# The last pair of a fused group-norm and banded-attention kernel: v behind the scores, outputs of the pair before it in a free buffer half, and the last results stored in pieces

## The chip, the cores and the metric

One Trainium2 chip; the kernel runs on 8 of its cores, all of which execute the same program on their own share of the rows. The metric is the time on the device of the slowest core, in microseconds (us). A profile of one execution on the slowest core comes with it: "core 4" in what follows, unless another is named.

## The reference

Input x is (2, 128, 256, 256): two images of 128 rows (T) with 256 positions (F) and 256 channels (C). Over each image a group norm without weights (32 groups of 8 channels); then, for each row, attention with 4 heads of 64 over the 256 positions, in which a position sees only those within 16 of it; then an output projection, and x is added:

```python
qkv = _gn(x).reshape(B * T, F, C) @ w_in.T + b_in
q, k, v = heads(qkv)                    # 4 heads of 64
scores = einsum('bhid,bhjd->bhij', q, k) / sqrt(64)
scores = where(abs(i - j) <= 16, scores, -inf)
out = einsum('bhij,bhjd->bhid', softmax(scores), v)
y = out @ w_out.T + b_out
return x + y
```

All data is float32.

## The kernel before

Each core owns 32 rows of one image and reads the image's other 96 rows for the statistics. In the first 110 us or so it loads everything, sums the group statistics on VectorE, ScalarE and TensorE, and keeps its own rows turned (channels on partitions) in x_raw. Then it works through its rows in 16 pairs (TOGETHER is 2, PAIRS 16, LAST 15), which are processed as one ring of 512 tokens. Nothing of the change lies before the last pair.

Every engine has its own queue, an order written out by hand, with semaphores between them. For pair t:

- ScalarE (x_high) and POOL (x_low) split the centred pair into a high and a low float32r part in xT[:, t % 2]: xT has two halves, one for even and one for odd pairs. L614 to L771.
- TensorE (project_q, project_k, project_v) multiplies them with the split weights, three products of 512 columns for each of two k and two tiles: 12 products for q, 12 for k, 12 for v. The PSUM tile ring has four banks of 512: QV (two banks) takes q and later v, KS (two banks) takes k and later the scores.
- ScalarE copies q (keep_q, L649, into q_apart) and k (keep_k, L639, into k_sb) out of PSUM; v waits for q_kept, as it overwrites q's banks. VectorE's turn_v (L936) transposes v in blocks into v_sb and so frees QV.
- scores(t) on TensorE: 64 small products into KS. VectorE adds the mask and finds peaks (for the last pair row by row, L917 and L922, where the others have L901, L926, L907), ScalarE takes exponents (L669; for the last pair exponent(LAST, s), L661, eight blocks a row), VectorE divides (divide_exps: sum L965, reciprocal L967, product L969) and transposes prob into probT (L976, semaphore p_turned).
- weigh_pair(t) multiplies probT with v_sb into ps_o (128 products); for the last pair weigh_last(s) does one row of it (72 products), before into the ring's banks (last_weighed).
- o_high on ScalarE (L678, by rows L685) and o_low on VectorE (L942, by rows L947) split the result into oT, and project_out(t) multiplies oT with the split w_out: 24 products of 256 columns, 12 for each row, into ps_y[:, 0] and ps_y[:, 1]. VectorE's keep_y_row (L954) adds it to the residual in x_raw, which POOL's residual(t) (L755) has prepared as x + bias, and SP's store(t) writes 512 KB to DRAM. L347 is the line of every product of TensorE, a helper's.

In steady state these overlap over pairs: project_out runs two pairs behind, weigh_pair one pair behind. The order on TensorE at the end is

```python
            project_v(LAST)
            scores(LAST)
            weigh_pair(LAST - 1)
            project_out(LAST - 2)

            pe.wait_ge(s_masked, PAIRS)
            keep_warm(WARM_LAST, ring[:, KS.start])
            pe.wait_ge(v_turned, PAIRS)
            weigh_last(0, TOGETHER, True)
            project_out(LAST - 1)
            weigh_last(1, TOGETHER, True)
            for s in range(TOGETHER):
                project_out(LAST, (s,))
```

keep_warm issues products (here 3) whose result nobody reads.

Of the kernel before, what the change touches and what calls it, by code (L numbers as in the profile page):

```python
# [30 lines left out]
WARM_LAST = 3  # L31
# [18 lines left out]
def banded_attention(nc, x_own, x_rest, w_in_t, w_out_t, b_in_c, b_out_r, mask_d, unit_d, mine_d, out):  # L50
# [50 lines left out]
    with ExitStack() as ctx:  # L101
# [174 lines left out]
        def last_weighed(s):  # L276

            return ring[:, bank_set(s), 0:SEQ]
# [17 lines left out]
        def _(sp):  # L296
# [35 lines left out]
            for t in range(PAIRS):  # L332
                load_residual(t)
                if t >= 2:
                    store(t - 2)
            store(LAST - 1)
            for u in range(TOGETHER):
                sp.wait_ge(y_kept, TOGETHER * LAST + u + 1)
                rows = slice(TT // 2 * u, TT // 2 * (u + 1))
                sp.dma_start(out_pairs[:, LAST, rows], residual_of(LAST)[:, rows]).then_inc(y_out, 16)  # L340

            sp.wait_ge(y_out, 16 * (PAIRS + 1))

        @block.tensor
        def _(pe):
# [140 lines left out]
            def scores(t):  # L486


# [36 lines left out]
            def weigh_last(part, parts, done):  # L525

                first, end = (len(ROW_BLOCKS) * n // parts for n in (part, part + 1))
                pe.wait_ge(p_turned, TOGETHER * LAST + ROW_BLOCKS[end - 1][0] + 1)
                for s, m, h in ROW_BLOCKS[first:end]:
# [10 lines left out]
            def project_out(t, rows=(0, 1)):  # L540
# [3 lines left out]
                pe.wait_ge(olo_made, t + 1 if t < LAST else LAST + rows[0] + 1)  # L544
                for u in rows:
# [48 lines left out]
        def _(act):  # L594
# [78 lines left out]
            def o_high(t):  # L673
                act.wait_ge(o_done, t + 1)
                if t >= 1:

                    act.wait_ge(y_done, TOGETHER * t)
                act.activation(oT[:, 0], ps_o[:], ACT.Identity).then_inc(ohi_made, 1)  # L678

            def o_high_row(t, s):  # L680
                act.wait_ge(o_done, t + s + 1)

                act.wait_ge(y_done, TOGETHER * (t - 1) + s + 1)
# [120 lines left out]
        def _(dve):  # L804
# [135 lines left out]
            def o_low(t):  # L940
                dve.wait_ge(ohi_made, t + 1)
                dve.tensor_tensor(oT[:, 1], ps_o[:], oT[:, 0].bitcast(F32), ALU.subtract).then_inc(olo_made, 1)  # L942
# [120 lines left out]
```

## Time and profile before

| | us |
|---|---|
| median of 3 runs (lowest to highest) | 382.61 (382.28 to 384.14) |
| the profiled execution | 382.68 |
| its span, first to last instruction of core 4, the slowest | 381.1 |
| span of the other cores | 378.9 to 380.7 |
| TensorE busy | 295.1 (77%) |
| VectorE busy | 272.1 (71%) |
| ScalarE busy | 205.9 (54%) |
| POOL busy | 140.0 (37%) |

A busy share is of the whole span. The granted TensorE clock is 1.00 of full speed (2.4 GHz) from 122 us on in core 4's page and half of it between about 55 and 118 us, in the statistics.

### The profile page before, as it was taken

What the parts mean: (1) busy time and instruction counts of PE and PEld (TensorE: products, weight loads), DVE (VectorE), ACT (ScalarE), POOL (GpSimd) and SP (SyncE); (2) the same over time, 40 slices, a digit from 0 to 9 for tenths busy, and PEclk for the clock granted to TensorE, in tenths of its full rate; (3) what the DMA queues carried; (4) which work ended last, traced back from release to release, by engine and by line L of the source; (5) the groups of instructions that cost most, each with busy time, mean ns of one, the idle gap of its engine ahead of it and who ended that gap; (6) DMA issues with size and microseconds to landing.
All of it is one profiled execution on the core that took longest, in us unless ns stands there. A gap on an engine that the chain in (4) does not pass through costs nothing.

```text
span 381.1 us, 10788 instructions; the slowest of 8 cores (378.9 to 381.1 us)
## 1 busy us (share of the span) xinstructions
PE 295.1 (77%) x4260; PEld 250.8 (66%) x4260; DVE 272.1 (71%) x523; ACT 205.9 (54%) x442; POOL 140.0 (37%) x104
## 2 busy tenths in 40 slices
PE   0076631111069998999999999999999999999985
PEld 0064431111058786988889888898898988889885
DVE  0196758565997589687686876878768677697784
ACT  0099999755986456273462643626436264361450
POOL 1000010000013997628357283572744728430002
PEclk9999985555557999999999999999999999999999
DMA  7999999999970310215043140331413404123004
GB/s 193 309 340 357 329 341 347 334 348 332 260 227 14 100 58 2 64 49 112 18 96 82 33 113 27 87 81 35 112 35 79 103 14 113 44 72 109 7 28 140
DMA packets 25298, 52.80 MB, mean 139 GB/s; under 512 B 1056, under 2 KB 22048, under 8 KB 24480
## 3 DMA queue, kind: packets, MB, share of 16 engines
q1 hardware_dynamic: 25248, 52.12, 45.3%
q8 instruction: 34, 0.56, 0.6%
q14 instruction: 16, 0.13, 0.1%
HBM read 43.72 MB, written 8.39 MB: 137 GB/s over the span
## 4 chain that ended last, share of the span: by engine, by line
PE 62%; DMA 12%; issue 11%; ACT 8%; DVE 5%; POOLq 1%; SPq 0%; DVEq 0%; ACTq 0%
PE ring L347 41%; PE ps_y L347 12%; PE ps_o L347 8%; DMA stat_ring<-in_x_rest 7%; DMA mine<-in_mine 4%; ACT ring L614 4%; ACT x_raw L598 2%; ACT q_apart L649 2%; PE ring L364 1%; DVE score L907 1%; DVE x_raw L954 1%; DVE peak L926 1%; POOLq L101 1%; DVE score L901 1%; ACT prob L661 0%
## 5 line engine op out<-in xcount | busy, mean ns | idle before, releaser
L347 PE MATMUL ring<-xT,w_hi 128*128 128x512 f32 x384 | 122.5, 403 | 3.1 <-ACT q_apart L649 1.9
L811 DVE BATCH_NORM_STATS2 lane_stat<-stat_ring 128x6 f32<-128x256 f32 (+1 forms) x236 | 70.8, 378 | 41.6 <-DMA stat_ring<-in_x_own 21.4
L347 PEld LDWEIGHTS ring<-xT,w_hi 128*128 128x128 f32 x384 | 70.0, 188 | 24.3 <-issue 8.2
L347 PE MATMUL ring<-xT,w_lo 128*128 128x512 f32 x192 | 74.9, 396 | 0.0
L768 POOL TENSOR_TENSOR xT<-x_centred,xT 128x1024 fp32r<-128x1024 f32 x15 | 36.0, 2397 | 82.8 <-ACT xT L624 82.1
L678 ACT ACTIVATE oT<-ps_o 128x1024 fp32r<-128x1024 f32 x15 | 15.4, 1029 | 83.2 <-PE ps_o L347 81.8
L764 POOL TENSOR_SCALAR x_centred<-x_raw,neg_mean 128x512 f32<-128x512 f32 x30 | 54.8, 1836 | 6.2 <-DVE xT L875 6.2
L755 POOL TENSOR_TENSOR x_raw<-x_raw,b_out 128x1024 f32<-128x1024 f32 x16 | 38.3, 2396 | 36.0 <-DVE probT L976 32.6
L614 ACT ACTIVATE ring<-stat_ring,minus_first 128x256 f32<-128x256 f32 (+1 forms) x104 | 44.9, 431 | 12.2 <-DMA stat_ring<-in_x_rest 12.0
L347 PE MATMUL ps_y<-wo_hi,oT 128*128 128x256 f32 x256 | 49.1, 283 | 0.9 <-DVE x_raw L954 0.9
L649 ACT ACTIVATE q_apart<-ring,bq 64x512 f32<-64x512 f32 x62 | 42.2, 681 | 4.0 <-PE ring L347 3.2
L364 PE MATMUL ring<-unit,stat_ring 128*128 128x128 f32 x128 | 20.6, 295 | 27.6 <-DMA mine<-in_mine 20.0
L347 PEld LDWEIGHTS ps_y<-wo_hi,oT 128*128 128x128 f32 x256 | 40.7, 189 | 2.0 <-issue 1.2
L347 PEld LDWEIGHTS ring<-xT,w_lo 128*128 128x128 f32 x192 | 36.1, 188 | 8.4
L347 PE MATMUL ps_o<-lane_sum,share_one 128*128 128x16 f32 (+2 forms) x16 | 4.5, 359 | 47.2 <-ACT ring L614 47.2
L778 POOL TENSOR_TENSOR lane_moved<-lane_stat,first_mean 128x48 f32<-128x48 f32 (+3 forms) x9 | 2.6, 287 | 103.6 <-DVE lane_stat L811 54.0
L624 ACT ACTIVATE xT<-x_raw,neg_mean 128x512 fp32r<-128x512 f32 x32 | 21.4, 717 | 28.4 <-PE ring L347 28.4
L364 PEld LDWEIGHTS ring<-unit,stat_ring 128*128 128x128 f32 x128 | 15.0, 151 | 33.0 <-issue 33.0
L347 PE MATMUL ps_y<-wo_lo,oT 128*128 128x256 f32 x128 | 36.2, 283 | 0.0
L347 PEld LDWEIGHTS ps_o<-lane_sum,share_one 128*128 128x128 f32 x16 | 4.1, 317 | 48.4 <-issue 48.4
L347 PE MATMUL ring<-k_sb,q_apart 128*64 128x64 f32 x1024 | 33.4, 224 | 0.0
L347 PEld LDWEIGHTS ring<-k_sb,q_apart 128*64 128x64 f32 x1024 | 31.2, 138 | 2.9 <-issue 1.1
(79 smaller groups left out, 444.5 us busy)
## 6 DMA issues: line engine op xcount, KB each, us to landing
stat_ring<-in_x_rest SPq DMA_DIRECT2D x5, 4096.0 KB, 24.7
stat_ring<-in_x_own SPq DMA_DIRECT2D x2, 4096.0 KB, 22.5
x_raw<-in_x_own SPq DMA_DIRECT2D x16, 512.0 KB, 6.2
out<-x_raw SPq DMA_DIRECT2D x15, 512.0 KB
stat_ring<-in_x_rest SPq DMA_DIRECT2D x1, 2048.0 KB, 23.0
stat_ring<-in_x_rest SPq DMA_DIRECT2D x2, 1024.0 KB, 15.8
w_in<-in_w_in_t SPq DMA_DIRECT2D x1, 768.0 KB, 10.8
mask<-in_mask SPq DMA_DIRECT2D x1, 512.0 KB, 7.8
```

What stands on the lines that cost most here:

```text
L101: with ExitStack() as ctx:
L347: return pe.matmul(o, l, r, start=start, stop=stop)
L364: last = pe.transpose(ring[:, done % (2 * KH), P * j:P * (j + 1)], slot(piece)[:, TT * pair + j, P * k:P * (k + 1)], unit[:])
L598: act.activation(x_raw[:, n // KH, n % KH].rearrange("c (p j) -> c j p", j=TT), ring[:, n % (2 * KH)].rearrange("c (j p) -> c j p", j=TT), ...
L614: act.activation(ring[:, done % (2 * KH), 0:UNITS[u] * GS].rearrange("p (j c) -> p j c", c=GS), slot(piece)[:, :, first:first + GS], funct ...
L624: last = act.activation(xT[:, t % 2, 0, k, HALO:HALO + RING], x_raw[:, t, k], ACT.Identity, bias=neg_mean[:, k:k + 1])
L649: last = act.activation(q_apart[lanes, m, :, e], ring[lanes, QV.start + m].rearrange("p (a b) -> p a b", b=QB), ACT.Identity, bias=bq[lane ...
L678: act.activation(oT[:, 0], ps_o[:], ACT.Identity).then_inc(ohi_made, 1)
L755: pool.tensor_tensor(residual_of(t), residual_of(t), b_out[:].unsqueeze(1).broadcast_to([P, TT, C]), ALU.add).then_inc(res_made, 1)
L764: last = pool.tensor_scalar(x_centred[:, k], x_raw[:, t, k], neg_mean[:, k:k + 1], None, ALU.add)
L768: pool.tensor_tensor(xT[:, h, 1, :, tokens], x_centred[:], xT[:, h, 0, :, tokens].bitcast(F32), ALU.subtract).then_inc(xlo_made, 1)
L811: last = dve.bn_stats(lane_stat[:, u, g].rearrange("p e s -> p (e s)"), slot(piece)[:, :, first:first + GS])
```

## The change

It concerns the last two pairs only:

1. TensorE: project_v(LAST) moves from ahead of scores(LAST) to behind project_out(LAST - 2). project_out(LAST - 1) moves from between the two weigh_last to ahead of both. keep_warm there is dropped. scores(LAST) now names its wait for q_kept.
2. Buffers: pair 14's split outputs (heads_out) go into xT[:, 0], the half that pair 15 doesn't use, and no longer into oT; its projection (projected) goes into the QV banks once v is turned, no longer into ps_y. The last pair's second row is weighed into ps_o, its first into the two KS banks; of its last row's projection the second half of the columns goes into bank KS.start.
3. VectorE: turn_v(LAST) moves behind the first row's division and row 0 of pair 13; o_low of pair 14 stands between the reciprocal and the product of the first row; row 1 of pair 13 moves behind the second row's transpose; the last row's addition is made in two halves of 256 columns (keep_y_half).
4. POOL: the last residual waits for last_peak where it waited for p_turned.
5. SP: the stores of pairs 13 and 14 go out by rows (256 KB each), the last row in two pieces of 128 KB.

```diff
-WARM_LAST = 3
...
         def last_weighed(s):
 
-            return ring[:, bank_set(s), 0:SEQ]
+            return (ring[:, KS], ps_o)[s][:, :, 0:SEQ]
+
+        def heads_out(t):
...
+            return xT[:, 0, :, :, HALO:HALO + RING] if t == LAST - 1 else oT[:]
+
+        def projected(t, u, n):
...
+            if t == LAST - 1:
+                bank = ring[:, QV.start + u]
+            elif (t, u, n) == (LAST, 1, 1):
+                bank = ring[:, KS.start]
+            else:
+                bank = ps_y[:, u]
+            return bank[:, C * n:C * (n + 1)]
+
+        def projected_row(t, u):
+            return (ring if t == LAST - 1 else ps_y)[:, u]
...
-                if t >= 2:
+                if 2 <= t < LAST:
                     store(t - 2)
...
+            for t in (LAST - 2, LAST - 1, LAST):
+                for u in range(TOGETHER if t < LAST else 1):
+                    sp.wait_ge(y_kept, TOGETHER * t + u + 1)
+                    row = slice(TT // 2 * u, TT // 2 * (u + 1))
+                    sp.dma_start(out_pairs[:, t, row], residual_of(t)[:, row]).then_inc(y_out, 16)
+            for n in range(TT // 2):
+                row = slice(TT // 2 + n, TT // 2 + n + 1)
+                sp.wait_ge(y_kept, TOGETHER * LAST + n + 2)
+                sp.dma_start(out_pairs[:, LAST, row], residual_of(LAST)[:, row]).then_inc(y_out, 16)
...
+                if t == LAST:
+
+                    pe.wait_ge(q_kept, KH * (t + 1))
                 pe.wait_ge(k_kept, KH * (t + 1))
...
+                heads = heads_out(t)
+                if t == LAST - 1:
+
+                    pe.wait_ge(v_turned, PAIRS)
                 for u in rows:
-                    if t >= 1:
+                    if t == LAST:
+
+                        pe.wait_ge(y_kept, TOGETHER * (LAST - 2) + u + 1)
+                    elif 1 <= t < LAST - 1:
...
-                            last = three(ps_y[:, u, C * n:C * (n + 1)],
-                                         oT[:, 0, k, cols], oT[:, 1, k, cols],
+                            last = three(projected(t, u, n),
+                                         heads[:, 0, k, cols], heads[:, 1, k, cols],
                                          wo_hi[:, k], wo_lo[:, k], k)
+                        if (t, u, n) == (LAST, TOGETHER - 1, 0):
+                            last.then_inc(y_done, 1)
...
-            project_v(LAST)
             scores(LAST)
             weigh_pair(LAST - 1)
             project_out(LAST - 2)
+            project_v(LAST)
+            project_out(LAST - 1)
 
             pe.wait_ge(s_masked, PAIRS)
-            keep_warm(WARM_LAST, ring[:, KS.start])
-            pe.wait_ge(v_turned, PAIRS)
             weigh_last(0, TOGETHER, True)
-            project_out(LAST - 1)
             weigh_last(1, TOGETHER, True)
...
-                    pool.wait_ge(p_turned, TOGETHER * (t + 1))
+                    pool.wait_ge(last_peak, TOGETHER)
...
+            def keep_y_half(n):
+                dve.wait_ge(y_done, TOGETHER * LAST + TOGETHER + n)
+                y = x_raw[:, LAST, 1, C * n:C * (n + 1)]
+                dve.tensor_tensor(y, projected(LAST, 1, n), y, ALU.add).then_inc(y_kept, 1)
...
-                turn_v(t)
                 if t == LAST:
                     mask_and_peak_by_rows(t)
-                    divide_exps(t, 0)
-                    o_low(t - 1)
-                    keep_y(t - 2)
+                    divide_exps(t, 0, between=lambda: o_low(LAST - 1))
+                    keep_y_row(t - 2, 0)
+                    turn_v(t)
                     divide_exps(t, 1)
+                    keep_y_row(t - 2, 1)
                     o_low_row(t, 0)
                     keep_y_row(t - 1, 0)
                     o_low_row(t, 1)
                     keep_y_row(t - 1, 1)
-                    keep_y(t)
+                    keep_y_row(t, 0)
+                    for n in range(2):
+                        keep_y_half(n)
                     break
+                turn_v(t)
```

divide_exps calls its argument between() behind the reciprocal; o_high and o_low use heads_out, keep_y_row uses projected_row. Line numbers of the changed kernel are higher by 22 to 42 (L347 becomes L369).

TensorE behind k of the last pair, before: v (ring from xT, waits q_kept), then the scores (ring from k_sb), then pair 14's weighing (ps_o).

```order
L347 MATMUL ring<-xT,w_hi 128x512 [waits q_kept]
L347 MATMUL ring<-xT,w_hi 128x512
L347 MATMUL ring<-xT,w_lo 128x512
L347 MATMUL ring<-xT,w_hi 128x512 x2
L347 MATMUL ring<-xT,w_lo 128x512
L347 MATMUL ring<-xT,w_hi 128x512 x2
L347 MATMUL ring<-xT,w_lo 128x512
L347 MATMUL ring<-xT,w_hi 128x512 x2
L347 MATMUL ring<-xT,w_lo 128x512
L347 MATMUL ring<-k_sb,q_apart 64x64 [waits k_kept]
L347 MATMUL ring<-k_sb,q_apart 64x64 x31
L347 MATMUL ps_o<-probT,v_sb 64x64 [waits olo_made,p_turned]
```

With the change:

```order
L369 MATMUL ring<-xT,w_lo 128x512
L369 MATMUL ring<-k_sb,q_apart 64x64 [waits q_kept,k_kept]
L369 MATMUL ring<-k_sb,q_apart 64x64 x31
L369 MATMUL ps_o<-probT,v_sb 64x64 [waits olo_made,p_turned]
L369 MATMUL ps_o<-probT,v_sb 64x64 x35
```

The scores follow k at once; their wait for k_kept, once behind 12 products of v, stands right behind k.

TensorE from the end of pair 13's projection (ps_y), before: filler, the first row's weighing (ring from probT), then pair 14's projection.

```order
L347 MATMUL ps_y<-wo_lo,oT 128x256
L347 MATMUL ps_y<-wo_hi,oT 128x256
L347 MATMUL ring<-wo_hi 128x512 [waits s_masked]
L347 MATMUL ring<-wo_hi 128x512 x2
L347 MATMUL ring<-probT,v_sb 64x32 [waits v_turned,p_turned]
L347 MATMUL ring<-probT,v_sb 64x32 x3
L347 MATMUL ring<-probT,v_sb 64x64 x12
L347 MATMUL ring<-probT,v_sb 64x32 x4
L347 MATMUL ring<-probT,v_sb 64x64 x16
L347 MATMUL ps_y<-wo_hi,oT 128x256 [waits olo_made,y_kept]
```

With the change, from the end of v on:

```order
L369 MATMUL ring<-xT,w_hi 128x512 x2
L369 MATMUL ring<-xT,w_lo 128x512
L369 MATMUL ring<-wo_hi,xT 128x256 [waits olo_made,v_turned]
L369 MATMUL ring<-wo_lo,xT 128x256
L369 MATMUL ring<-wo_hi,xT 128x256 x2
```

Pair 14's projection (ring from xT) follows v and waits for v_turned, ahead of both weighings, with no filler.

VectorE from the first row's sum (total) on, before:

```order
L965 TENSOR_REDUCE total<-prob 128x8 [waits exp_done]
L967 RECIPROCAL total<-total 128x8 [waits total_made]
L969 TENSOR_TENSOR prob<-prob,total 128x512 [waits total_inverted]
L976 STREAM_TRANSPOSE probT<-prob 128x512 [waits p_made,o_done]
L942 TENSOR_TENSOR oT<-ps_o,oT 128x1024 [waits ohi_made]
L954 TENSOR_TENSOR x_raw<-ps_y,x_raw 128x512 [waits res_made,y_done] x2
L965 TENSOR_REDUCE total<-prob 128x8 [waits exp_done]
L967 RECIPROCAL total<-total 128x8 [waits total_made]
L969 TENSOR_TENSOR prob<-prob,total 128x512 [waits total_inverted]
L976 STREAM_TRANSPOSE probT<-prob 128x512 [waits p_made,o_done]
```

With the change:

```order
L1004 TENSOR_REDUCE total<-prob 128x8 [waits exp_done]
L1006 RECIPROCAL total<-total 128x8 [waits total_made]
L976 TENSOR_TENSOR xT<-ps_o,xT 128x2x512 [waits ohi_made]
L1011 TENSOR_TENSOR prob<-prob,total 128x512 [waits total_inverted]
L1018 STREAM_TRANSPOSE probT<-prob 128x512 [waits p_made,o_done]
L988 TENSOR_TENSOR x_raw<-ps_y,x_raw 128x512 [waits res_made,y_done]
L969 STREAM_TRANSPOSE v_sb<-ring 128x2x16x32 [waits v_done,o_done]
L1004 TENSOR_REDUCE total<-prob 128x8 [waits exp_done]
L1006 RECIPROCAL total<-total 128x8 [waits total_made]
L1011 TENSOR_TENSOR prob<-prob,total 128x512 [waits total_inverted]
L1018 STREAM_TRANSPOSE probT<-prob 128x512 [waits p_made,o_done]
L988 TENSOR_TENSOR x_raw<-ps_y,x_raw 128x512 [waits res_made,y_done]
```

o_low of pair 14 (into xT) has moved ahead of the product, row 0 of pair 13 (x_raw from ps_y) is alone, and v's transpose (v_sb), which was ahead of the masks, stands between the rows' divisions.

## Rows read from the trace of the kernel before

**Rows 1.** Chain of waits on the page: span share by engine.

```profile
PE 62%; DMA 12%; issue 11%; ACT 8%; DVE 5%; POOLq 1%; SPq 0%; DVEq 0%; ACTq 0%
```

**Rows 2.** Windows: length, PE, PEld, DVE, ACT, POOL busy, PEclk, DMA share, GB/s.

```profile
358.78:362.82 4.04, 4.04 (x194) 3.90 (x193) 2.92 (x4) 0.14 (x1) 0.00 (x0) 1.00 0.02 4
362.82:365.79 2.97, 2.97 (x30) 2.97 (x25) 1.86 (x4) 1.90 (x8) 0.00 (x0) 1.00 0.00 0
365.79:377.87 12.08, 9.99 (x197) 8.80 (x195) 8.98 (x15) 4.14 (x11) 2.37 (x1) 1.00 0.22 72
```

**Rows 3.** Timeline, 355 to 364 us: start, length, operation, [idle before, releaser].

```profile
355.69 1.27 ACT L639 ACTIVATE k_sb<-ring,b_in 128x512 f32<-128x512 f32 x2
...
355.81 0.70 PE L347 MATMUL ring<-xT,w_hi 128*128 128x512 f32 x2
...
359.03 1.25 DVE L936 STREAM_TRANSPOSE v_sb<-ring 128x1024 f32<-128x1024 f32 x1 [0.55 <-PE ring L347]
...
361.05 0.69 DVE L917 TENSOR_TENSOR score<-ring,mask 128x512 f32<-128x512 f32 x1 [0.77 <-PE ring L347]
...
362.68 2.04 ACT L661 ACTIVATE prob<-score,peak 128x64 f32<-128x64 f32 x8 [5.72 <-DVE peak L922]
...
363.23 0.69 DVE L922 TENSOR_REDUCE peak<-score 128x8 f32<-128x512 f32 x1
```

**Rows 4.** Timeline, core 4, 364.8 to 369.2 us.

```profile
364.82 0.69 DVE L965 TENSOR_REDUCE total<-prob 128x8 f32<-128x512 f32 x1 [0.90 <-ACT prob L661]
...
365.91 0.69 DVE L969 TENSOR_TENSOR prob<-prob,total 128x512 f32<-128x512 f32 x1
366.05 1.03 ACT L678 ACTIVATE oT<-ps_o 128x1024 fp32r<-128x1024 f32 x1 [1.33 <-PE ps_y L347]
366.78 0.71 DVE L976 STREAM_TRANSPOSE probT<-prob 128x512 f32<-128x512 f32 x1 [0.17 <-DVE prob L969]
...
367.41 1.19 DVE L942 TENSOR_TENSOR oT<-ps_o,oT 128x1024 fp32r<-128x1024 f32 x1
...
367.64 1.46 PE L347 MATMUL ring<-probT,v_sb 32*64 32x32 f32 x72 [0.99 <-DVE probT L976]
368.52 1.27 DVE L954 TENSOR_TENSOR x_raw<-ps_y,x_raw 128x512 f32<-128x512 f32 x2
```

**Rows 5.** Timeline, core 4, 372.5 us to the end.

```profile
372.51 1.28 PE L347 MATMUL ring<-probT,v_sb 32*64 32x32 f32 x72
...
373.96 0.60 ACT L685 ACTIVATE oT<-ring 128x512 fp32r<-128x512 f32 x1 [2.25 <-PE ring L347]
...
374.67 0.69 DVE L947 TENSOR_TENSOR oT<-ring,oT 128x512 fp32r<-128x512 f32 x1 [1.13 <-ACT oT L685]
...
376.10 0.36 PE L347 MATMUL ps_y<-wo_hi,oT 128*128 128x256 f32 x1 [0.69 <-DVE x_raw L954]
...
377.87 0.69 DVE L954 TENSOR_TENSOR x_raw<-ps_y,x_raw 128x512 f32<-128x512 f32 x1 [1.32 <-PE ps_y L347]
```

**Rows 6.** SP's last stores; windows: length, PEclk, DMA share, GB/s.

```profile
376.63 2.38 SPq L340 DMA_DIRECT2D out<-x_raw  x2
...
377.00:377.50 0.50, 1.00 1.02 344
...
379.00:379.50 0.50, 1.00 0.50 172
...
380.00:380.50 0.50, 1.00 0.64 211
```

**Rows 7.** Timeline, core 4, 337.5 to 340.6 us: POOL and VectorE side by side.

```profile
337.57 2.40 POOL L755 TENSOR_TENSOR x_raw<-x_raw,b_out 128x1024 f32<-128x1024 f32 x1 [3.37 <-DMA x_raw<-in_x_own]
...
338.69 1.84 DVE L969 TENSOR_TENSOR prob<-prob,total 128x512 f32<-128x512 f32 x1
```

**Rows 8.** TensorE at 1.2 GHz: timeline of core 4; a window of core 5.

```profile
114.86 4.29 PE L347 MATMUL ps_y<-wo_hi 128*128 128x512 f32 x10
...
378.50:379.00 0.50, 0.00 (x0) 0.00 (x0) 0.00 (x0) 0.00 (x0) 0.00 (x0) 0.77 0.89 305
```

More of the change, by code:

```diff
@@ L333, in _ @@
                 load_residual(t)
-                if t >= 2:
+                if 2 <= t < LAST:
                     store(t - 2)
[L336 to L342, printed above, removed]
+            for t in (LAST - 2, LAST - 1, LAST):
[7 more added lines that the diff above has]
+                sp.dma_start(out_pairs[:, LAST, row], residual_of(LAST)[:, row]).then_inc(y_out, 16)
+            sp.wait_ge(y_out, 16 * (LAST - 2 + 2 * TOGETHER + 1 + TT // 2))
         @block.tensor
@@ L528, in weigh_last @@
                 pe.wait_ge(p_turned, TOGETHER * LAST + ROW_BLOCKS[end - 1][0] + 1)
+                if part == 0:
+                    pe.wait_ge(v_turned, PAIRS)
                 for s, m, h in ROW_BLOCKS[first:end]:
@@ L544, in project_out @@
                 pe.wait_ge(olo_made, t + 1 if t < LAST else LAST + rows[0] + 1)
+                heads = heads_out(t)
+                if t == LAST - 1:
+                    pe.wait_ge(v_turned, PAIRS)
                 for u in rows:
-                    if t >= 1:
+                    if t == LAST:
+                        pe.wait_ge(y_kept, TOGETHER * (LAST - 2) + u + 1)
+                    elif 1 <= t < LAST - 1:
                         pe.wait_ge(y_kept, TOGETHER * (t - 1) + u + 1)
@@ L674, in o_high @@
                 act.wait_ge(o_done, t + 1)
-                if t >= 1:
+                if 1 <= t < LAST - 1:
                     act.wait_ge(y_done, TOGETHER * t)
-                act.activation(oT[:, 0], ps_o[:], ACT.Identity).then_inc(ohi_made, 1)
+                act.activation(heads_out(t)[:, 0], ps_o[:], ACT.Identity).then_inc(ohi_made, 1)
             def o_high_row(t, s):
                 act.wait_ge(o_done, t + s + 1)
-                act.wait_ge(y_done, TOGETHER * (t - 1) + s + 1)
+                if s == 0:
+                    act.wait_ge(y_done, TOGETHER * (LAST - 1))
                 part = slice(SEQ * s, SEQ * (s + 1))
@@ L941, in o_low @@
                 dve.wait_ge(ohi_made, t + 1)
-                dve.tensor_tensor(oT[:, 1], ps_o[:], oT[:, 0].bitcast(F32), ALU.subtract).then_inc(olo_made, 1)
+                heads = heads_out(t)
+                dve.tensor_tensor(heads[:, 1], ps_o[:], heads[:, 0].bitcast(F32), ALU.subtract).then_inc(olo_made, 1)
             def o_low_row(t, s):
@@ L953, in keep_y_row @@
                 y = x_raw[:, t, s]
-                dve.tensor_tensor(y, ps_y[:, s], y, ALU.add).then_inc(y_kept, 1)
+                dve.tensor_tensor(y, projected_row(t, s), y, ALU.add).then_inc(y_kept, 1)
+            def keep_y_half(n):
+                dve.wait_ge(y_done, TOGETHER * LAST + TOGETHER + n)
+                y = x_raw[:, LAST, 1, C * n:C * (n + 1)]
+                dve.tensor_tensor(y, projected(LAST, 1, n), y, ALU.add).then_inc(y_kept, 1)
             def keep_y(t):
@@ L958, in keep_y, with divide_exps @@
                     keep_y_row(t, s)
-            def divide_exps(t, s):
+            def divide_exps(t, s, between=None):
                 now = TOGETHER * t + s + 1
@@ L967, in divide_exps @@
                 dve.reciprocal(total[:, blocks], total[:, blocks]).then_inc(total_inverted, 1)
+                if between is not None:
+                    between()
                 dve.wait_ge(total_inverted, now)
```

## The prediction

> **What bounds the kernel now.** I read first the chain of waits by engine: TensorE carries 62% of the path that ended last, ScalarE 8%, VectorE 5% [rows 1]. The reader is to see that the path is TensorE's, and that a change elsewhere pays only where TensorE stands still for it. The diff touches nothing before the last pair, so I read only the stretch from 355.7 us on, by windows and by timeline. There TensorE is busy without a gap: v of the last pair from 355.81 to the scores at 358.78 (2.97 us), the scores with the weighing of pair 14 (4.04), the projection of pair 13 (2.97) [rows 2, 3]. Then it stands still: 0.99 us ahead of the last pair's first weighing, behind three filler products [rows 4], and 0.69 us ahead of the very last row's projection [rows 5]. Behind TensorE's last product come one VectorE addition and one store, and then the span ends.
>
> All times below are of core 4's trace, whose span is 381.1 us; the profiled execution took 382.68, so 1.58 lies around the span. The median of the runs shown, 382.61, is 0.07 below it, which I neglect. Half a per cent, about what a measurement of this kernel can tell from no change, is 1.9 us.
>
> **The change, part by part.** I carry the new tail forward in time, from the point where both orders are alike: the end of k's last product of pair 15, and ScalarE's two k_sb passes, which end at 355.69 + 1.27 = 356.96 [rows 3]. A hand-over from one engine to the next I take as 0.15 us, from the transpose that ends at 366.78 + 0.71 = 367.49 and TensorE's start at 367.64 [rows 4].
>
> *v leaves the place ahead of the scores.* The scores need k_sb, and v's 2.97 us covered that pass. Uncovered, they start at 356.96 + 0.15 = 357.11 and not at 358.78 [rows 2]: 1.67 us earlier, while TensorE now waits 1.3 us. Scores and weighing take 4.04, the projection of pair 13 takes 2.97, so v starts at 357.11 + 7.01 = 364.12. In the old place VectorE's transpose, at 359.03, came 3.22 behind v's start at 355.81 [rows 3]; now v can be turned at 367.34.
>
> *The mask, peak and exponent path* moves with the scores. Mask at 361.05 − 1.67 = 359.38, exponents at 361.01, ended after 2.04 at 363.05; VectorE's sum at 364.82 − 1.67 = 363.15 [rows 3, 4]. The pass behind sum and reciprocal comes 1.09 later (364.82 to 365.91), and there, at 364.24, now stands the moved o_low of pair 14. Its other condition is o_high, which now has xT's free half to write and need not wait for the projection of pair 13: ScalarE 363.05 + 1.03, and a hand-over, gives 364.23. So it costs no wait, only its place of 1.11 us ahead of the product of prob and total, which runs at 365.35. The transpose of prob comes 0.87 behind, at 366.22, and row 0 of pair 13 another 0.63 behind, at 366.85 [rows 4]. That pass costs 0.60 (two take 1.27, one 0.67), so v's transpose starts at 367.45, 0.11 after it could, takes 1.25, and ends at 368.70. What is queued behind it, the second row's division, needs 4 us and is finished before TensorE wants it, since a whole projection lies between.
>
> *The projection of pair 14 waits for v's transpose*, since its results go into the banks that v leaves. TensorE has no other work: from v's end (364.12 + 2.97) to 368.85 is the new wait, 1.76 us. The filler products, which covered part of the old one, are gone; on the path they cost nothing before, as the wait was there anyway. The projection takes 2.97 and ends at 371.82. Both weighings follow at once, as their probT halves are there. From a weighing's start to ScalarE's o_high is 1.45 (372.51 to 373.96), to o_low 0.71, and o_low takes 0.69 [rows 5]. With a hand-over the last pair's first row is projected from 371.82 + 1.45 + 0.71 + 0.69 + 0.15 = 374.82.
>
> *The last row waits for nothing*: its oT half is ready by then, and pair 14 no longer holds ps_y. Before, it stood 0.69 us for that [rows 5]. It starts half a projection later, 374.82 + 1.49 = 376.31, and VectorE's last addition comes 1.77 after that start, as from 376.10 to 377.87 [rows 5]: 378.08. It now has 256 columns. The nearest rows are 0.69 for 512 and 1.19 for 1024 [rows 4, 5], 0.50 for each 512 columns, so about 0.44: end at 378.52. Before it ended at 377.87 + 0.69 = 378.56. **Computing gains 0.04 us.**
>
> *The last store is half as large.* Before, SP issued the last 256 KB at the end of its 376.63 to 379.01 row; transfers had thinned to 172 GB/s by 379.0 to 379.5 and data still moved until about 380.3 [rows 6]. So the backlog was gone, and this store had its own full time. At 344 GB/s 256 KB take 0.76, 128 KB 0.38. The earlier pieces are issued 0.5 to 1.2 us apart (VectorE 375.3, 376.5, 377.3, 377.8 by the same steps), never more than 0.77 us of data at once, so they should be out of the way. **Gain 0.38 us**, between 0 (a fixed landing time) and 0.76.
>
> *POOL's last residual* waits for the last peak, ended at 363.23 + 0.69 − 1.67 = 362.25, not for the last transpose. It runs until 362.4 + 2.4 = 364.8, where VectorE has a sum, a reciprocal and a read of ps_o. I price it at 0. In this trace a product of prob and total that began while POOL was in such an addition took 1.84 us and not 0.69 [rows 7]; the next one stands at 365.35, clear of it by 0.55. The Trainium skill, page "SBUF — State Buffer", section "Who interferes with whom", has the mechanism: a VectorE instruction with two inputs in SBUF is blocked by a GpSimd instruction that reads SBUF, one with a single such input isn't. By that rule the late place before was harmless too, and the new one would hurt only if the order slipped.
>
> Sum: −0.04 − 0.38 = −0.42. 382.68 − 0.42 = 382.26, **382.3 us**.
>
> **The rivals.**
>
> *All that was removed shows as time.* Were nothing waited for after 357.11, the work would be 4.04 + 2.97 + 2.97 (v) + 2.97 + 2 × 1.28 (weighings) + 2.97 = 18.48, and the last product would end 2.20 us sooner than in my timing (375.59 against 374.82 + 2.97): 382.26 − 2.20 = 380.1. For it speaks that the products are the same, with filler gone. Against it speak v's transpose, 1.25 us of VectorE that nothing covers, and the first row's 1.45 + 0.71 + 0.69, which had a projection beside it before and now has only a weighing. Chance 0.07.
>
> *The clock falls in the new wait.* Place: TensorE's 1.76 us ahead of the projection of pair 14, with 1.3 us more shortly ahead and no filler. On core 5, whose last product ended at 376.8, the granted clock was 0.77 of full speed over 378.5 to 379.0, so it fell some 2 us after TensorE stopped [rows 8]. At 1.2 GHz ten products of 512 columns took 4.29 us, 0.43 each [rows 8]; at 2.4 GHz twelve take 2.97 to the next start, 0.25: a factor of 1.73. If the clock fell, both projections at 1.73 would cost 2 × 2.97 × 0.73 = 4.3, that is 386.6; with one only 384.4. It decides if the clock falls before 368.85. Against it: the wait is shorter than core 5's, and the clock stood at 1.00 from 365.79 to 377.87, over both idle times of now [rows 2]. The Trainium skill, page "TensorE: Matmul & The Clock Gate", section "Why this matters for your kernels", warns against idle gaps between bursts, as an idle array goes back to half rate; by it this would be the side to watch, and core 5's row agrees that idling lowers it. Chance 0.10, the one rival on the slower side.
>
> *POOL holds the product.* If POOL's addition begins 0.6 us later than I have it, VectorE's product loses up to 1.84 − 0.69 = 1.15, v's transpose and all behind it as much: 383.4. Chance 0.06.
>
> *The change does not shorten the end*: five small stores pile up, or a store's landing is fixed. Then 382.26 + 0.38 = 382.6. Chance 0.09.
>
> **How the numbers follow.** The forecast has 0.68; the predicted time is its own, 382.3. Its own bounds are the store (0 to −0.76) and some ten hand-overs known to about 0.05 each; with the third and fourth rival the range is 381.2 to 383.6. It leaves out the first and the second rival, 0.17. Faster by over 0.5% (below 380.7) is the first rival and a little of the forecast's edge, 0.08. Slower by over 0.5% is the clock, 0.10, less its mild forms: 0.09. The same, 0.83.
>
> **What would show it.** In the changed profile: TensorE idle of 1.3 us ahead of the scores, ended by ScalarE's k_sb; about 1.8 ahead of the ring products that read xT as heads, ended by VectorE's v_sb transpose; about 0.4 behind the two weighings, ended by VectorE's oT; none ahead of the last row. VectorE's last addition about 0.44 us long, ending where it did before, give or take 0.3; span end about 2.1 behind it, where 2.5 stood. Granted clock 1.00 throughout. Wrong would be: an idle time ahead of the pair 14 projection above 2.3 or below 1.3, a product of prob and total near 1.8 us, a clock below 1.00 ahead of the last product, or a last store that lands as late as before.

## The result, and the profile after

| | before | after |
|---|---|---|
| median of 22 runs each, us | 382.77 | 383.54 |
| ratio of the times, 95% interval | | 1.0019 [1.0012, 1.0027] |
| span of the slowest core in the profiled execution | 381.1 (core 4) | 381.5 (core 1) |

So the change costs 0.8 us, by its interval 0.5 to 1.0: slower, though by less than half a per cent. The range held it; the forecast, 0.4 us faster, did not come. One of the 22 runs after took 410.81 us, in a slower state of the chip, and is left out of the ratio.

First the path. Its shares are those of before: TensorE 63% where [rows 1] has 62, ScalarE 9, VectorE 4. Then TensorE in the tail, on core 1, the slowest (timeline: start, length, operation, [idle before, releaser]):

```profile
356.42 2.08 PE L369 MATMUL ring<-k_sb,q_apart 128*64 128x64 f32 x64 [1.19 <-ACT k_sb L671]
358.43 1.04 PE L369 MATMUL ps_o<-probT,v_sb 32*64 32x64 f32 x54
360.19 1.37 PE L369 MATMUL ps_o<-probT,v_sb 32*64 32x64 f32 x74 [0.72 <-issue]
361.50 0.39 PE L369 MATMUL ps_y<-wo_hi,oT 128*128 128x256 f32 x1
...
364.48 0.63 PE L369 MATMUL ring<-xT,w_hi 128*128 128x512 f32 x2
...
369.02 0.36 PE L369 MATMUL ring<-wo_hi,xT 128*128 128x256 f32 x1 [1.57 <-DVE v_sb L969]
...
372.02 1.28 PE L369 MATMUL ring<-probT,v_sb 32*64 32x32 f32 x72
373.12 1.50 PE L369 MATMUL ps_o<-probT,v_sb 32*64 32x32 f32 x72
375.13 0.36 PE L369 MATMUL ps_y<-wo_hi,oT 128*128 128x256 f32 x1 [0.51 <-DVE oT L981]
```

And the other engines beside it, same core:

```profile
355.01 1.27 ACT L671 ACTIVATE k_sb<-ring,b_in 128x512 f32<-128x512 f32 x2
...
361.75 2.41 POOL L788 TENSOR_TENSOR x_raw<-x_raw,b_out 128x1024 f32<-128x1024 f32 x1 [21.81 <-DVE peak L955]
...
364.49 0.68 DVE L1011 TENSOR_TENSOR prob<-prob,total 128x512 f32<-128x512 f32 x1
...
367.62 1.25 DVE L969 STREAM_TRANSPOSE v_sb<-ring 128x1024 f32<-128x1024 f32 x1 [0.99 <-PE ring L369]
...
373.48 0.60 ACT L718 ACTIVATE oT<-ring 128x512 fp32r<-128x512 f32 x1 [8.32 <-PE ring L369]
374.18 0.69 DVE L981 TENSOR_TENSOR oT<-ring,oT 128x512 fp32r<-128x512 f32 x1 [2.17 <-ACT oT L718]
...
378.34 0.42 DVE L993 TENSOR_TENSOR x_raw<-ring,x_raw 128x256 f32<-128x256 f32 x1 [0.29 <-PE ring L369]
```

One thing here nothing in the prediction answers to: pair 14's weighing is cut in two. Behind 54 of its 128 products TensorE stands for 0.72 us, a stall, and the releaser is "issue": the profile shows no semaphore and no other engine that it waited for. Before, these products ran in one piece, 4.04 us with the scores [rows 2]; here it is 361.50 − 356.42 = 5.08.

Measured from the start of the two k_sb passes, which I call zero:

| | forecast | after, core 1 | before |
|---|---|---|---|
| scores start | +1.42 | +1.41 | +3.09 |
| projection of pair 13 starts | +5.46 | +6.49 | +7.13 |
| v starts | +8.43 | +9.47 | +0.12 |
| projection of pair 14 starts | +13.16 | +14.01 | |
| first row's projection starts | +19.13 | +20.12 | |
| last addition ends | +22.83 | +23.75 | +22.87 |

The last addition's end is the same on all eight cores before (22.87 to 22.89). After, it goes with the stall, core by core: 0.17 us of stall and +23.19; 0.45 and +23.44; 0.72 and +23.73 to +23.75 (five cores); 1.00 and +23.99. That is about one us for one, with some 0.3 us on top that the idle time doesn't show: on core 1 a stall of 0.72 lengthens scores and weighing by 1.04.

Over the eight cores of one profiled execution each: the last addition ends 0.80 later in the mean (23.67 against 22.87), the span ends 2.74 behind it where 2.90 stood, and zero itself comes at 353.99 where it was at 354.42. The last of these has nothing to do with the change (nothing ahead of it is touched) and shows by how much two single profiles differ: by half of the effect looked for.

### The profile page after: what moved, and what is told of

The parts are those of the page before. It is cut to its first block, busy times and chain, and to the rows that moved or that the text cites. A ratio compares the mean times of both kernels' runs of the same rounds, so it can differ in the third digit from the quotient of the medians.

```text
span 381.5 us, 10787 instructions; the slowest of 8 cores (379.6 to 381.5 us)
## 1 busy us (share of the span) xinstructions
PE 294.0 (77%) x4257; PEld 250.3 (66%) x4257; DVE 273.7 (72%) x524; ACT 205.2 (54%) x442; POOL 140.1 (37%) x104
## 4 chain that ended last, share of the span: by engine, by line
PE 63%; DMA 12%; issue 11%; ACT 9%; DVE 4%; SPq 0%; ACTq 0%; DVEq 0%
PE ring L369 41%; PE ps_y L369 13%; PE ps_o L369 8%; DMA stat_ring<-in_x_rest 7%; DMA mine<-in_mine 5%; ACT ring L646 4%; ACT q_apart L681 2%; ACT x_raw L630 2%; PE ring L386 1%; DVE score L940 1%; DVE peak L959 1%; DVE score L934 1%; DVE v_sb L969 1%; ACT prob L701 0%; DVE q_apart L923 0%
## 5 line engine op out<-in xcount | busy, mean ns | idle before, releaser
L369 PE MATMUL ring<-xT,w_hi 128*128 128x512 f32 x384 | 122.4, 403 | 3.0 <-ACT q_apart L681 2.2
L369 PEld LDWEIGHTS ring<-xT,w_hi 128*128 128x128 f32 x384 | 70.0, 188 | 23.9 <-issue 7.8
L369 PE MATMUL ring<-xT,w_lo 128*128 128x512 f32 x192 | 74.9, 396 | 0.0
L710 ACT ACTIVATE oT<-ps_o 128x1024 fp32r<-128x1024 f32 x14 | 14.4, 1028 | 83.3 <-PE ps_o L369 83.3
L369 PE MATMUL ps_y<-wo_hi,oT 128*128 128x256 f32 x236 | 45.0, 282 | 0.5 <-DVE oT L981 0.5
L386 PE MATMUL ring<-unit,stat_ring 128*128 128x128 f32 x128 | 20.8, 298 | 28.9 <-DMA mine<-in_mine 21.5
L369 PEld LDWEIGHTS ring<-xT,w_lo 128*128 128x128 f32 x192 | 36.1, 188 | 8.4
L369 PE MATMUL ps_o<-lane_sum,share_one 128*128 128x16 f32 (+2 forms) x16 | 4.5, 359 | 45.2 <-ACT ring L646 45.2
L369 PEld LDWEIGHTS ps_y<-wo_hi,oT 128*128 128x128 f32 x236 | 37.5, 189 | 1.3 <-issue 0.6
L369 PEld LDWEIGHTS ps_o<-lane_sum,share_one 128*128 128x128 f32 x16 | 4.1, 316 | 46.4 <-issue 46.4
L369 PE MATMUL ps_o<-probT,v_sb 32*64 32x64 f32 (+1 forms) x1992 | 33.2, 219 | 1.4 <-issue 0.7
L369 PE MATMUL ring<-k_sb,q_apart 128*64 128x64 f32 x1024 | 33.4, 223 | 1.2 <-ACT k_sb L671 1.2
L369 PEld LDWEIGHTS ring<-k_sb,q_apart 128*64 128x64 f32 x1024 | 31.2, 138 | 4.1 <-issue 2.3
```

What stands on the lines that cost most here:

```text
L369: return pe.matmul(o, l, r, start=start, stop=stop)
L386: last = pe.transpose(ring[:, done % (2 * KH), P * j:P * (j + 1)], slot(piece)[:, TT * pair + j, P * k:P * (k + 1)], unit[:])
L710: act.activation(heads_out(t)[:, 0], ps_o[:], ACT.Identity).then_inc(ohi_made, 1)
```

## The experiments

The theory at this point: a block of TensorE's instructions comes too late, and the change put fast instructions where it is needed. Rivals: an operand of product 54 is late; or the small stores, POOL's early residual, or v's new wait carry the loss.

A count helps to follow them. Each MATMUL record has a weight load beside it, and the scores' 32 products have 64 records each of both: so a float32 product is four instructions, a product of the split parts or of a weighing two, a wait one. On the page of after, TensorE has 4257 matmuls and as many loads, 8514 and some 230 waits, and a DMA queue of kind "instruction" moved 34 packets of 0.56 MB in all: 16 KB a packet, and 257 instructions a packet, which I take as blocks of 256. That the queue is TensorE's is inferred from this agreement. Counted so, product 54 of after's last weighing stands at place 188 modulo 256 of the stream.

**Everything behind the start shifted by 65 instructions.** 32 small products and a wait early in the statistics:

```diff
+                if piece == OWN_PIECES + 2:
+                    pe.wait_ge(wo_high_made, 1)
+                    for _ in range(32):
+                        mm(ps_warm[:, 0:64], wo_hi[:, 0, 0:P], wo_hi[:, 0, 0:64])
```

> The change, with 32 products of 64 columns added to TensorE's stream in the statistics stage, where it idles; they only move the place of everything behind them in the stream, by about 64 instructions (each product is a weight load and a matmul). Theory A (code supply: the stall of 0.2 to 1.0 us behind product 54 of pair 14's weighing, on all 8 cores, is the end of a block of instructions that was asked for too late): the stall leaves product 54, it moves to about product 22 or goes away, and the time falls to 382.6 to 382.9, ratio 0.999 to 1.001 against the kernel before. Theory B (the stall belongs to the work itself, to the idle time ahead of the scores or to a data wait, wherever the code lies): it stays behind product 54 at about 0.7 us, and the time stays at 383.5.

Measured: 395.03 us, ratio 1.0294 [1.0274, 1.0315]. In the last pair nothing stalls any more, and from the scores' start to the end of the last addition it takes 21.28 us, where after has 22.34 and the forecast had 378.52 − 357.11 = 21.41. But the ordinary pairs, which mostly took 15.66 us each, now mostly take 16.0 to 16.8 (one 19.8), and the timeline of one shows why (core 4):

```profile
305.00 2.08 PE L369 MATMUL ring<-k_sb,q_apart 128*64 128x64 f32 x64
307.02 1.96 PE L369 MATMUL ps_o<-probT,v_sb 32*64 32x64 f32 x114
309.40 0.45 PE L369 MATMUL ps_o<-probT,v_sb 32*64 32x64 f32 x14 [0.43 <-issue]
```

and the list of waits, same core (engine and tile, releaser: us in total, times, longest):

```profile
PE ps_o L369 <- issue: 9.6, 14, 1.4
```

The cut is now behind product 114, fourteen times on this core, up to 1.4 us (on core 5 once 2.5). It stands behind product 119 in the early pairs and 113 in the last of the fourteen, as each pair is 513 instructions long and so starts one place later. This weighing starts at place 216, and 216 + 2 × 114 is 188 modulo 256 again. So the stall belongs to a place in the stream, no operand does this, and 65 instructions far ahead cost 11 us, many times what the change could win or lose. The expected 382.6 to 382.9 us was missed for that reason. And the forecast's chain from the scores to the end holds where nothing stalls: 21.28 against 21.41.

**The same on the kernel before**, 116 such products, so that its last scores start at the same place as after's (207 against 206).

> The kernel before, with 116 such products in the statistics stage, which puts its scores and weighing of the last pairs where the change has them relative to blocks of 256 instructions (24 instructions back, as v no longer lies ahead of them). Theory A in its plain form (the position alone decides): an idle time put down to issue appears within the weighing of pair 14, near product 54, perhaps of other pairs too, 0.2 to 1.0 us each, and the time rises by 0.4 us or more. Theory A with a condition (the block is late only because TensorE's stream also stood at the wait for k_sb, so that it was asked for late): no such idle time, 382.8. Theory B: no such idle time, 382.8.

Measured: 384.17, ratio 1.0018 [1.0006, 1.0029]. No stall, the last addition at +22.87. The small loss arises earlier, as far as one profile of each can tell: the first o_high comes at 144.2 to 146.1 on the eight cores and not at 142.5 to 144.4. So the place alone does not make the stall. In this kernel v's slow products lie ahead of the last pair's scores, in after they don't.

**v back ahead of the scores**, its transpose back ahead of the masks; all else of the change kept:

```diff
+            project_v(LAST)
             scores(LAST)
             weigh_pair(LAST - 1)
             project_out(LAST - 2)
-            project_v(LAST)
             project_out(LAST - 1)
```

> The change with one part undone: v of the last pair ahead of its scores again, on TensorE and on VectorE; everything else stays (pair 14's outputs in xT's half, its projection ahead of both weighings in v's banks, the rest). Theory C (moving v is a loss in itself: pair 14's projection then hangs on v's transpose): scores at 3.09 us behind the first k_sb pass, pair 14's projection waits for o_low only and starts at 367.25 in the time of the trace of before against 368.85 in the forecast and 369.7 measured, no stall in the weighing, last addition ends at 377.2, so 381.4 us, ratio about 0.996. Rival D (the earlier scores are what carries the change): 1.0 us or more slower than the change, 384.5.

Measured: 382.72, ratio **0.9975 [0.9964, 0.9986]**, 0.9 us faster than before. TensorE and VectorE on core 7, the slowest:

```profile
367.36 0.36 PE L369 MATMUL ring<-wo_hi,xT 128*128 128x256 f32 x1 [1.26 <-DVE xT L976]
...
370.35 1.28 PE L369 MATMUL ring<-probT,v_sb 32*64 32x32 f32 x72
...
371.88 1.47 PE L369 MATMUL ps_o<-probT,v_sb 32*64 32x32 f32 x72 [0.26 <-DVE probT L1018]
...
376.88 0.42 DVE L993 TENSOR_TENSOR x_raw<-ring,x_raw 128x256 f32<-128x256 f32 x1 [0.29 <-PE ring L369]
```

The last addition ends at about +21.3 on five cores (21.28 to 21.61 over all), 1.5 ahead of before in the mean. The waits are 1.26 and 0.26, on some cores a third of 0.30, where after has 1.19, 0.72, 1.57 and 0.51. So all the rest of the change, the freed buffers and the two projections side by side above all, is worth about 1.5 us at the last addition, and moving v gives all of that away and more, 2.3 us in the mean: it uncovers the k_sb pass and v's own transpose, and brings the stall. By the forecast's +22.83 the waits alone would have used up the 1.5, and the stall adds the other 0.8. Of the 1.5 the median of the times shows 0.9.

**The stores as before**: pairs 13 and 14 whole, the last row in one piece of 256 KB.

```diff
-            for t in (LAST - 2, LAST - 1, LAST):
...
+            store(LAST - 1)
+            for u in range(TOGETHER):
+                sp.wait_ge(y_kept, TOGETHER * LAST + 2 * u + 1)
```

> The change with SP's stores as before: pairs 13 and 14 as 512 KB each, the last pair as two of 256 KB; the two half additions stay. If the smaller last store ends sooner as forecast (0.38), this is 383.8 to 384.0, ratio 0.0005 to 0.001 above the change's 1.0019, and from the end of the last addition to the end of the span it takes 0.2 to 0.4 us longer. If landing is fixed: no difference from the change, 383.5.

Measured: 384.91, ratio 1.0037 [1.0023, 1.0052]; the same stalls, 0.45 to 1.00. From the last addition to the span's end it takes 2.96 in the mean (2.73 to 3.67), where after has 2.74. That points to a gain of 0.2 from the small stores, and the ratio is above the change's 1.0019 with intervals that overlap; but the run with 4 fillers below, with exactly after's stores, has 2.98. It is not resolved; that the small stores lose, as one rival had it, is not seen.

**A shift of 28 instructions and a wait**: 14 early products where the first had 32.

> The change with 14 added products in the statistics stage, which put 29 instructions ahead of everything behind them (28 and a wait). Counted from the built program, with two instructions for a product of fp32r or a transpose, four for one of float32 and one for a wait, the stalls of the change (behind product 54 of pair 14's weighing) and of the run with 32 products (behind products 119 to 114 of the weighings of the pairs) all lie at instruction 188 modulo 256. With 14 products that place falls behind product 9 of the ordinary weighings, with the next one 16 instructions past the end of the weighing, and near product 39 of the last one. Theory A' (TensorE stalls where a block boundary comes too soon behind the request for the block: two boundaries within one quick run of scores and weighing, or one boundary late in a run that follows a hold): no stall in the ordinary pairs; in the last weighing the stall is gone or under 0.3 us; from the scores' start to the end of the last addition 21.3 us as with 32 products, not 22.3; time 382.4 to 382.9, ratio 0.998 to 1.000. Theory B (0.7 us of stall belongs to the hold ahead of the scores, whatever the position): stall of 0.7 us stays, ratio 1.002.

Measured: 399.02, ratio 1.0428 [1.0407, 1.045], the worst of all. What was expected of the ordinary pairs failed. They stall, just past their weighing, in q's products:

```profile
306.10 2.09 PE L369 MATMUL ps_o<-probT,v_sb 32*64 32x64 f32 x128
310.56 0.63 PE L369 MATMUL ring<-xT,w_hi 128*128 128x512 f32 x2 [1.48 <-issue]
...
375.23 0.80 PE L369 MATMUL ps_o<-probT,v_sb 32*64 32x64 f32 x39
376.64 1.51 PE L369 MATMUL ps_o<-probT,v_sb 32*64 32x64 f32 x89 [0.61 <-issue]
```

The upper two rows are core 4's, the lower two core 0's, last pair. Both cuts stand at 188 modulo 256 by the count; in the last pair 29 instructions moved it from product 54 to product 39. Large products right behind the small ones do not keep a stall small: here it is 1.48 us among products that take a quarter us each, and up to 2.5 on core 0.

**POOL's residual back behind the last transpose.**

```diff
-                    pool.wait_ge(last_peak, TOGETHER)
+                    pool.wait_ge(p_turned, TOGETHER * (t + 1))
```

> The change with POOL's last residual behind the last p_turned again, all else as changed. Forecast's price of 0 for that part: POOL's addition then runs at about 371.5 to 374, beside additions of VectorE with one input in SBUF, the last additions find it done, and the time is the change's, ratio 1.001 to 1.003. Rival (its new place holds a product of VectorE, or its old one would): one product near 1.8 us in the profile here or there and 0.5 us or more between the two kernels.

Measured: 383.86, ratio 1.0034 [1.0021, 1.0047], the interval overlapping the change's. Stalls and last addition (+23.18 to +23.77) as in after. No gain and no cost of the early residual is resolved.

**v ahead of the scores, and pair 14's two rows projected one ahead of and one behind the first weighing**, on top of the third experiment; on VectorE pair 13's additions move behind the second row's division and the last pair's first o_low:

```diff
-            project_out(LAST - 1)
+            project_out(LAST - 1, (0,))
             weigh_last(0, TOGETHER, True)
+            project_out(LAST - 1, (1,))
             weigh_last(1, TOGETHER, True)
```

> v ahead of the scores as in e3_v_back, and pair 14's projection by rows around the first weighing (row 0, weighing of row 0, row 1, weighing of row 1); on VectorE both additions of pair 13 move behind the second division and the last pair's first o_low. By the rows of e3_v_back (waits of 1.25, 0.25 and 0.30 us, last addition's end 21.28 us behind the start of the k_sb passes): p_turned of the second row comes 0.6 us sooner, the first row's o_high and o_low hide behind the projection's second row, last addition's end at 20.8, time 0.5 us below e3_v_back, ratio 0.996 to 0.997. Rival (o_low of pair 14 and the last row's path set the end and don't move): as e3_v_back, 0.9975.

Measured: 381.84, ratio 0.9981 [0.9972, 0.9990], so not apart from the third. The last addition, expected at 20.8, came at +21.22 to +21.60. I had counted on a shorter chain, but apart from the wait of 1.25 (1.34 on one core, and 0.15 to 0.29 of "issue" on three) TensorE is never idle again, so its work sets the end. And the stores now come closer together (the first five by rows are issued within 3.4 to 3.7 us, where after has 10.4 to 11.2); the span ends 3.45 behind the last addition in the mean, 3.04 to 4.19.

**Fillers in the wait ahead of the scores.** They shift only the last pair, and so test the place directly. 4, 28 and 44 of them:

```diff
                     pe.wait_ge(q_kept, KH * (t + 1))
+                    for _ in range(4):
+                        mm(ring[:, QV.start, 0:64], wo_hi[:, 0, 0:P], wo_hi[:, 0, 0:64])
                 pe.wait_ge(k_kept, KH * (t + 1))
```

> The change, with 4 small filler products in the wait of 1.19 us ahead of the last pair's scores. They hold 8 instructions, take about 0.1 us inside a wait, and no pair before is touched. Theory P (the stall of 0.72 us in pair 14's weighing is a late block of instructions, tied to the place in TensorE's instruction stream): the stall moves from behind product 54 to behind product 50, its size hardly changes (0.5 to 1.0), last addition ends at +23.75 from the start of the two k_sb passes, ratio 1.001 to 1.003. Rival O (it is tied to the operands: product 54 of this weighing waits for something of another engine): it stays behind product 54.

> The same with 28 fillers, 56 instructions, about 0.8 us, still inside the wait. Theory P: the stall stands behind product 26, and the place at 188 modulo 256 is met again at product 89 of the last pair's 144. Its size tells two forms of P apart. P1 (the block comes at a fixed time after something that TensorE did earlier): the stall grows by what TensorE gets there sooner, to about 1.2 us, and the last addition ends at +23.7 as before. P2 (the stall depends on how many fast instructions lie between the last wait and the place; ordinary pairs meet it at product 18 and don't stall): it shrinks to under 0.4 or vanishes, the last addition ends between +22.7 and +23.3, ratio 0.998 to 1.001. Rival O: stall of 0.72 behind product 54, ratio 1.002.

> The same with 44 fillers, 88 instructions, about 1.2 us, just filling the wait. Theory P: a stall, if any, stands behind product 10. P1: about 1.4 us, last addition at +23.7. P2: none, last addition where the forecast had it, +22.7 to +22.9, ratio 0.998 to 1.000: then the stall alone carries what the prediction missed. Rival O: stall behind product 54, ratio 1.002 or more. Rival F (a filled wait keeps the instruction supply going, whatever the place): no stall in this run and a small one in the run with 28, and neither stands at the place of P.

With 4: 383.38, ratio 1.0026 [1.0010, 1.0042]. The timeline of core 1:

```profile
353.62 2.08 PE L369 MATMUL ring<-k_sb,q_apart 128*64 128x64 f32 x64 [0.69 <-ACT k_sb L673]
355.63 1.02 PE L369 MATMUL ps_o<-probT,v_sb 32*64 32x64 f32 x50
357.39 1.39 PE L369 MATMUL ps_o<-probT,v_sb 32*64 32x64 f32 x78 [0.73 <-issue]
```

From product 54 to product 50, as theory P said, on all eight cores, with 0.19 to 0.74 us. That rules out rival O: an operand does not move with the count.

With 28 and 44 the stall is gone from the last pair, but the runs are slower: 385.73, ratio 1.0074 [1.0050, 1.0099], and 388.56, 1.0154 [1.0130, 1.0179]. The fillers were not hidden: I had taken them at under 0.03 us each. The one with 44, core 1:

```profile
355.65 6.11 PE L369 MATMUL ring<-wo_hi 128*128 128x64 f32 x44
361.69 3.68 PE L369 MATMUL ring<-k_sb,q_apart 128*64 128x64 f32 x64
```

and its windows (length, PE, PEld, DVE, ACT, POOL busy, PEclk, DMA share, GB/s):

```profile
355.65:358.65 3.00, 3.00 (x28) 3.00 (x28) 2.28 (x5) 1.15 (x2) 0.00 (x0) 1.00 0.02 5
359.00:361.50 2.50, 2.50 (x16) 2.50 (x15) 0.00 (x0) 0.00 (x0) 0.00 (x0) 0.59 0.00 0
361.70:365.30 3.60, 3.60 (x65) 3.48 (x64) 0.00 (x0) 0.00 (x0) 0.00 (x0) 0.50 0.00 0
366.50:367.50 1.00, 1.00 (x84) 1.00 (x78) 1.00 (x2) 0.31 (x2) 0.00 (x0) 1.00 0.00 0
```

Two things. A filler costs 3.00 / 28 = 0.107 us at the full clock; the weight loads are busy 3.00 of 3.00, as are the products, so that the loads set this price is likely but not shown. And the granted clock fell from 1.00 to 0.50, with TensorE busy all the time by the profile; the scores took 3.68 us, not 2.08, and it was back at 1.00 in the weighing. With 28 the scores took 3.38 on core 1. So these two runs don't tell P1, P2 and F apart by the size of a stall: the fast products came 2 to 5.6 us later. On one core of the run with 28, core 5, the scores still took 2.08 us: there, with no stall and no slower clock, it takes 21.27 us from their start to the end of the last addition, where the forecast had 21.41.

**Where the late block shows.** In after's windows on core 1 the DMA engines are empty around the stall but for two tenths of a us:

```profile
357.00:357.50 0.50, 0.50 (x25) 0.50 (x22) 0.41 (x1) 0.00 (x0) 0.00 (x0) 1.00 0.00 0
357.50:357.60 0.10, 0.10 (x11) 0.10 (x8) 0.10 (x1) 0.00 (x0) 0.00 (x0) 1.00 0.85 164
357.60:361.30 3.70, 2.98 (x158) 2.77 (x155) 2.61 (x5) 0.99 (x5) 0.00 (x0) 1.00 0.00 0
361.30:361.40 0.10, 0.10 (x14) 0.10 (x6) 0.10 (x1) 0.10 (x2) 0.00 (x0) 1.00 0.69 164
```

164 GB/s over 0.1 us is 16.4 KB, one packet of the instruction queue. The trace holds the start and length of each such packet. This one begins at 357.51 and takes 1.36 us, and the stall, which ends at 360.19, ends 2.7 us behind its start and 1.3 behind its end. The same holds everywhere. In the profiles of all twelve kernels, on all cores, from 122 us on, TensorE has 247 idle times of 0.15 us or more with "issue" as releaser. 244 of them stand at place 187 or 188 modulo 256 (the three others are those of the run with pair 14's rows apart). Each of the 244 ends 1.1 to 1.6 us behind the end of such a packet, and nowhere is the place passed less than 1.1 us behind one. From a packet's start to the end of a stall it is 2.2 us at least. A weighing uses its 256 instructions in 2.09 us, so it can use up a block sooner than the next one comes. Three of the 244 are in the kernel before, in ordinary pairs, of 0.22 to 0.37 us.

The kernel before, core 1, one of its windows:

```profile
355.80:355.90 0.10, 0.10 (x2) 0.09 (x1) 0.10 (x1) 0.00 (x0) 0.00 (x0) 1.00 0.76 164
```

and its timeline:

```profile
356.60 2.08 PE L347 MATMUL ring<-k_sb,q_apart 128*64 128x64 f32 x64
358.61 2.09 PE L347 MATMUL ps_o<-probT,v_sb 32*64 32x64 f32 x128
```

There the packet comes 0.63 to 0.78 ahead of the scores on the eight cores, inside v; in after 0.98 to 1.63 behind their start. Place 188 is then met in the weighing behind product 42, about 359.3, some 3.4 us after the burst: in time. The packet follows TensorE's start behind the wait. With 4 fillers it still begins 0.98 to 1.47 behind the scores' start; with 28 and 44 it begins 1.0 to 1.5 behind the first filler, which is 1.7 to 2.5 and 3.9 to 5.8 ahead of the scores.

## Why the prediction was wrong

**The step that failed** is "Scores and weighing take 4.04": I took the duration of 192 small products out of the old order and put them, whole, behind a wait. They took 5.08 on core 1, and with the stalls of the others some 4.5 to 5.4. Neither the sum nor a rival had a price for TensorE's own instructions coming late. This is what the runs showed in its place: a stall of 0.17 to 1.00 us at a fixed place of the stream, which moves from product 54 to 50 with 4 fillers and to 39 with 14 early products, is absent from the last pair with v ahead of the scores (before, its shifted form and the third experiment), and ends 1.2 to 1.6 us behind the end of a 16 KB packet of instructions. The packet is late because it begins only behind the new wait, as its time on either side and with the fillers shows. Which instruction asks for it stays open, since the places worked out from other pairs don't agree. No run shows the whole time of the change without the stall.

How +1.04 at v's start became +0.92 at the end: the stall made v end late enough that VectorE had finished pair 13's row and turned v at once, a wait of 1.57 where 1.76 was forecast (−0.19); from there to the first row's projection 6.11 against 5.97 (+0.14); from there to the end 3.63 against 3.70 (−0.07).

**Steps that held.** The wait ahead of the scores (1.19 idle, 1.3 forecast, start within 0.01), ended by k_sb. The wait ahead of pair 14's projection, ended by v's transpose. The short wait behind the two weighings (0.49 to 0.78, about 0.4 forecast). None ahead of the last row. The last addition 0.42 long, 0.44 forecast. The residual on POOL at no cost, the product at 0.68. The length of the chain from the scores on: where nothing stalls, 21.28 against my 21.41, so that computing, as forecast, would have gained next to nothing.

**The last store** was mis-sized or not resolved: 0.38 forecast, 0.16 seen in the mean, and a like run with 2.98 shows that executions differ by more.

**The rivals.** *All that was removed shows*: no, v's transpose and the first row's chain stayed bare, as argued against it. *The clock falls*: not in this change; waits of 1.19 and 1.57 left it at 1.00 on all cores. The Trainium skill, page "TensorE: Matmul & The Clock Gate", section "Why this matters for your kernels", warns of gaps between bursts. In this trace the two gaps brought no fall, while the runs with 28 and 44 fillers met one with no gap in the profile. *POOL holds the product*: no. *The end not shortened* would have been 382.6, and the change came out slower than that.

So the sign came from a thing outside all my cases. That the time fell inside the range was luck, and 0.83 on "within half a per cent" held because all effects here are small beside 382 us, not because the chain was complete.

## What to carry to other kernels

When an edit reorders or inserts instructions of an engine that runs long series of tiny ones (two instructions in 0.016 us here), look in the changed trace for rows cut in two with "issue" as releaser, at the same product in each pair, and try a few instructions more or less ahead: 65 of them cost 11 us here, 29 cost 16. A wait directly ahead of such a series is a risk, since the next block may be asked for only behind it. Slow products ahead are no sure protection: in the last pair v's kept the series whole, in the ordinary pairs of the shifted runs it stalled with v's and a projection's products ahead of it. And test the parts of a change apart: the rest of it was worth about 1.5 us at the last addition, and the reordering of v, which came with it, turned that into a loss.

## What the runs showed that I had not expected

- TensorE ran out of instructions while its operands were ready: up to 2.5 us each time, at 188 modulo 256 of its stream, until 1.1 to 1.6 us behind the end of a 16 KB packet.
- The granted clock fell to 0.50 behind fillers of 64 columns though TensorE never stood idle by the profile: it was 1.00 for the first 3.0 us of them and 0.59 in the mean from 359.0 to 361.5.
- From the last addition to the end of the span it takes 2.1 to 2.2 us on every core of the run with 32 early products, whose spans lie between 385.7 and 393.4, but 2.2 to 3.3 in after, whose spans lie within 1.9 us of each other. That the cores' last stores hinder each other is a guess from this.
